# Issuing the self-attention scores of a pair of heads alternately from the two row halves of the array

## What was changed

scores(J) computes both heads of pair J. Its eight records alternate between the lower and the upper 64 rows of the array, each head into a bank of its own. It waits until the exponentials of both heads of the pair before are done. In iteration h, for odd h, it is issued behind transposes(h - 1), where before scores(h + 2) stood ahead of attend and transposes in each iteration. The arithmetic and the orders of the other engines stay the same.

```diff
-            def scores(h):
-                b, p2, lo = h // HEADS, h % HEADS // 2, h % 2 * DH
-                if h >= 2:
-
-                    pe.wait_ge(exp_done, h - 1)
-                if h % HEADS == 0:
+            def scores(J):
+
+                b, p2 = J // PAIRS, J % PAIRS
+                if J >= 1:
+
+                    pe.wait_ge(exp_done, 2 * J)
+                if p2 == 0:
                     pe.wait_ge(q_evac, b * 4 + 4)
                     pe.wait_ge(kv_evac, b * 8 + 8)
                 for t in range(QT):
-                    last = nc.tensor.matmul(bS[h % 2][:, t * S:(t + 1) * S], q[lo:lo + DH, b % 2, p2, t * P:(t + 1) * P],
-                                            k[lo:lo + DH, b % 2, p2, :], start=True, stop=True)
-                last.then_inc(s_done, 1)
+                    for e in range(2):
+                        lo = e * DH
+                        last = nc.tensor.matmul(bS[e][:, t * S:(t + 1) * S], q[lo:lo + DH, b % 2, p2, t * P:(t + 1) * P],
+                                                k[lo:lo + DH, b % 2, p2, :], start=True, stop=True)
+                        if t == QT - 1:
+                            last.then_inc(s_done, 1)
...
             scores(0)
-            scores(1)
             for h in range(NH2):
                 if h < NQKV:
                     project(1, h)
-                if h + 2 < NH2:
-                    scores(h + 2)
                 if h >= 4 and h % 2 == 0:
                     attend(h // 2 - 2)
                 if h >= 1:
                     transposes(h - 1)
+                if h % 2 and h + 1 < NH2:
+                    scores((h + 1) // 2)
```

## What the kernel has to compute

```python
def _attn(xq, xc, Wq, Wk, Wv, Wo, bo):
    B, N, _ = xq.shape
    S = xc.shape[1]
    q = (xq @ Wq).reshape(B, N, HEADS, D_HEAD)
    k = (xc @ Wk).reshape(B, S, HEADS, D_HEAD)
    v = (xc @ Wv).reshape(B, S, HEADS, D_HEAD)
    scale = D_HEAD ** (-0.5)
    scores = jnp.einsum('bnhd,bshd->bhns', q, k) * scale
    attn = jax.nn.softmax(scores, axis=-1)
    out = jnp.einsum('bhns,bshd->bnhd', attn, v).reshape(B, N, HEADS * D_HEAD)
    return out @ Wo + bo
...
x = _attn(_ln(x, g1, b1), _ln(x, g1, b1), Wq1, Wk1, Wv1, Wo1, bo1) + x
x = _attn(_ln(x, g2, b2), context, Wq2, Wk2, Wv2, Wo2, bo2) + x
x = _geglu_ff(_ln(x, g3, b3), Wp, bp, Wf, bf) + x
```

## The kernel as it stood

| | |
|---|---|
| time, median of 3 | 589.93 us (589.25 to 591.03) |
| span of the profiled execution, slowest core | 611.5 us |
| spans of the 8 cores in it | 592.9 to 611.5 us |
| busy: TensorE, VectorE, ScalarE, GpSimd | 80%, 75%, 52%, 45% |
| TensorE at_S, line 880 (scores) | 128 records, 41.5 us busy |
| TensorE, 447 to 478 us | 30.47 us of 31.00 busy, clock 0.81 |
| TensorE, 499 to 558 us | 57.05 us of 59.00 busy, clock 0.79 |
| VectorE maximum, line 1278 | 688 ns each |
| VectorE copy of the transposes, line 1290 | 688 ns each |
| GpSimd normalisation, line 809 | 1047 ns each |
| ScalarE exponential of half a head, line 1145 | 474 ns each |

### Its profile

How to read it: one execution, slowest core, us unless ns; L and a number is a source line. 1 busy time by engine, 2 the same in 40 slices (tenths; PEclk the granted TensorE clock), 3 DMA queues, 4 the chain that set the end, 5 groups by cost and what they waited for, 6 DMA issues and landing times. The chain is left out here.

```text
span 611.5 us, 6044 instructions; the slowest of 8 cores (592.9 to 611.5 us)
## 1 busy us (share of the span) xinstructions
PE 491.1 (80%) x2062; PEld 317.0 (52%) x2062; DVE 458.5 (75%) x474; ACT 316.6 (52%) x689; POOL 277.7 (45%) x201
## 2 busy tenths in 40 slices
PE   2748969959778887786995794777999999999977
PEld 1325546535445554453563563554756566665655
DVE  1039898998999999989899999997345544456553
ACT  4476657557376675655854865730333334342423
POOL 0034575656647746746665655555022332242120
PEclk9858868988897997988898998878688887888888
DMA  6910000000000000000000000000500000000000
GB/s 151 292 58 2 0 2 0 1 0 2 1 0 0 1 1 2 0 0 1 0 1 1 0 2 0 1 0 0 173 0 2 0 1 0 1 2 0 1 0 18
DMA packets 5542, 10.93 MB, mean 18 GB/s; under 512 B 900, under 2 KB 3176, under 8 KB 5416
## 3 DMA queue, kind: packets, MB, share of 16 engines
q1 hardware_dynamic: 5512, 10.54, 5.9%
HBM read 10.28 MB, written 0.26 MB: 17 GB/s over the span
## 5 line engine op out<-in xcount | busy, mean ns | idle before, releaser
L203 POOL TENSOR_TENSOR hs<-hs,Cb 128x960 f32<-128x960 f32 (+1 forms) x96 | 182.6, 1906 | 139.0 <-DVE hs L446 138.5
L446 DVE TENSOR_TENSOR_SCAN hs<-dA,psB 128x960 f32<-128x960 f32 x96 | 184.7, 1924 | 1.6
L604 PE MATMUL psY<-hs,eye 128*128 128x320 f32 (+1 forms) x512 | 170.8, 478 | 4.7 <-POOL hs L203 4.6
L330 ACT ACTIVATE dA<-dt,A 128x319 f32<-128x319 f32 x256 | 121.6, 550 | 44.8 <-DVE dt L413 39.7
L604 PEld LDWEIGHTS psY<-hs,eye 128*128 128x128 f32 x512 | 107.6, 218 | 43.3 <-issue 10.9
L575 PE MATMUL psB<-part,sel 96*128 96x320 bf16 (+2 forms) x336 | 56.1, 288 | 68.6 <-DVE hs L446 61.6
L436 DVE TENSOR_TENSOR psB<-psB,dtu 128x960 f32<-128x960 f32 x96 | 99.0, 1032 | 14.5 <-PE psB L575 14.5
L575 PEld LDWEIGHTS psB<-part,sel 96*128 96x128 bf16 x336 | 32.1, 104 | 103.1 <-DVE hs L446 79.1
L809 POOL TENSOR_TENSOR pr<-pr,rinv 128x512 f32<-128x512 f32 x32 | 33.5, 1047 | 90.5 <-DVE rinv L1284 90.5
L316 ACT ACTIVATE Cb<-psP 128x960 f32<-128x960 f32 (+3 forms) x48 | 40.2, 838 | 25.0 <-PE psP L575 25.0
L1145 ACT ACTIVATE pr<-at_S,nmax 128x256 f32<-128x256 f32 x64 | 29.8, 474 | 29.4 <-DVE nmax L1278 29.4
(11 more groups left out here) (168 smaller groups left out, 622.3 us busy)
## 6 DMA issues: line engine op xcount, KB each, us to landing
cw<-in_cw SPq DMA_DIRECT2D x4, 512.0 KB, 11.5
ip<-in_ip SPq DMA_DIRECT2D x4, 256.0 KB, 8.7
wq<-in_wq SPq DMA_DIRECT2D x2, 512.0 KB, 8.5
wo<-in_wo SPq DMA_DIRECT2D x2, 512.0 KB, 11.2
sel<-in_sel SPq DMA_DIRECT2D x1, 768.0 KB, 10.2
Wop<-in_op SPq DMA_DIRECT2D x4, 128.0 KB
wk<-in_wk SPq DMA_DIRECT2D x1, 512.0 KB, 9.9
wv<-in_wv SPq DMA_DIRECT2D x1, 512.0 KB, 11.2
```

The lines of the kernel that those rows point to most:

```text
L203: nc.gpsimd.tensor_tensor(hs[:, (U * NP + i) % HRING, 0:n, t0:], hs[:, (U * NP + i) % HRING, 0:n, t0:], Cb[:, U % 2, n0:n0 + n, t0:], ALU. ...
L330: last = nc.scalar.activation(dA[:, i % RING, m, 1:T], dt[:, U % 2, h, 1:T], ACT.Exp, scale=A[:, a:a + 1])
L446: nc.vector.tensor_tensor_scan(hs[:, (U * NP + i) % HRING, 0:n].rearrange("p n t -> p (n t)"), dA[:, i % RING, 0:n].rearrange("p n t -> p ...
L604: last = nc.tensor.matmul(psY[h][:, t0:T], eye[:], hs[:, (U * NP + i) % HRING, m, t0:], start=(n0 + m == 0), stop=(n0 + m == NS - 1))
```

## Measured

Change in run time: +1.5%.

The changed kernel takes 599.94 us (median of 4 runs, 598.29 to 600.96), the kernel before 590.48 us on the same chip (median of 4). The medians lie 9.5 us apart. The estimated ratio is 1.0146, with a 95% interval of 1.011 to 1.0183: slower by about 8.6 us (6.5 to 10.8).

The account below looks back on a forecast made before the run. It took TensorE to set the pace before and a ring through VectorE and GpSimd after: +8 for ten plain pairs, -6 gaps, +3 copies, 0 projection pairs, -2 first pairs, so +3 us: 593 us, 8 chances in 10 for 583 to 600.

Parts of the forecast that it names:

- Some 20 us of TensorE work goes: Two-image self-attention: eight score records, row halves side by side, take about 1.3 us in place of 2.5, 16 times.
- The ring at 5.9 to 6.0 us: Self-attention pair: scores 1.34, VectorE's maxima and copies 2.6, reciprocal to GpSimd 0.2, GpSimd 1.04, transposes 0.68, then next scores.
- 5.1 us for a pair before: Kernel before, pair without extra work: two scores, two transposes, one attend, 5.10 us between first scores, TensorE never idle.
- +0.8 a pair: Self-attention pairs without projections: ten of them go from 5.1 to 5.9 us, +8 us in all.
- Pairs with projections come to 7.2, as before.: Four self-attention pairs with projections and two more VectorE copies: 7.2 us (3.0 and 4.2), unchanged.
- The first two pairs, forecast to gain 2 us: First two self-attention pairs, which have no copies: each gains 1 us, -2 us together.
- The gaps that swallow other products, and the copies in the ring, -6 and +3: Last eight pairs: about 6 of 13 us other products fall into gaps; VectorE's copies and residual, ScalarE's key copies cost +3.
- The forecast's way to the other side: Self-attention: gaps swallow more products, granted clock of 0.8 rises with idle time: 582 us; faster by over 0.3%: 0.27.

Follow-up runs that it names:

- the second one of the kernel before: A second profile of the kernel before, no edit, taken because in the first every core spent some stage at a granted clock near 0.75 to 0.80: 592.08 us.

## Afterwards

### Why the prediction was right, and where its size was off

The prediction was 593 us, slower by 3, with a range of 583 to 600; the kernel takes 599.94 us and is slower by 8.6 us (ratio 1.0146, 1.011 to 1.0183). The direction and its reason, freed TensorE work that becomes a wait in a ring, were right. The size was not: nearly three times the forecast, 0.06 us inside the range, so that the range held is luck.

**The main cause.** The scores of a pair now wait behind the transposes of the even head, and both score banks are filled at once. In a pair without projections this closes a ring: scores, maximum, copy, maximum, copy, reciprocal, GpSimd's normalisation, transposes, next scores. It takes 5.61 us, where TensorE's own work took 4.31 us before without a gap. With the scores moved ahead of those transposes and nothing else changed, the kernel took 590.5 us (ratio to the kernel before 0.9957), the pair 4.36 us, and the heads, from first scores to last transposes, 90.9 us instead of 102.4. That VectorE's copies belong to the ring is shown by the run with the reciprocal ahead of them: 5.01 us, one copy of 0.60 less, and 596.6 us in all.

**Three parts, of which two nearly cancel.** The heads took 90.2 us before, on cores at full clock. With a pair's scores waiting for both heads' exponentials, at the old place and with the two halves parted by transposes, they took 98.7, of which up to 3.4 us (an estimate: 20 us at a mean granted clock of 0.83) is a lower clock: this coupling of the two heads costs 5.1 to 8.5 us. With the halves side by side they took 90.9: that gives 4.4 to 7.8 back. (One core at like clock narrows this, as an estimate, to about 6.1 and 5.4.) The place behind the transposes adds 11.5, which makes 102.4. The change as a whole is +12.2 us at full clock.

**"Some 20 us of TensorE work goes."** Right in kind. Eight records take 1.07 us where four took 1.06. The first pair ran so already before, so it is 15 times about 1.06 and not 16 times 1.26: 16 us at full clock. On core 0 TensorE was busy with scores for 34.9 us before and 18.2 with the change, 16.7 less. The time became waits: on core 0 VectorE waited 50.4 us for scores, 11.9 before.

**The ring at 5.9 to 6.0 us.** Right in every link, and slightly too long: 5.61, since it was priced from a core at a granted clock of about 0.8: scores until VectorE starts and transposes took 1.16 and 0.56 us and not 1.34 and 0.68.

**The step that failed: 5.1 us for a pair before.** It was read from the slowest core of the profile, whose granted clock in the attention was about 0.8. VectorE, ScalarE and GpSimd do not slow with TensorE's clock (maximum and copy took 0.69 us in both profiles of the kernel before, the exponential of half a head 0.47, the normalisation 1.05), so a low clock stretches the TensorE-bound kernel before and hardly the ring after. At full clock a pair before is 4.31 us, and the step is +1.3 and not +0.8 a pair. Cores 0, 6 and 7 of that same profile stood at a clock of 1.00 in the attention; core 6 shows 4.30 us for the pair (486.05 to 490.35 us). That the profiled span was 611.5 us beside a measured 589.93 was the warning.

**"Pairs with projections come to 7.2, as before."** The same fault. Before they take 6.0 us at full clock (7.2 at 0.8), with the change 6.86. Over the five pairs of that stretch, core 0, 28.4 became 33.0 us: 4.6 us where 0 was forecast. (A pair is counted here from the scores that are issued in an odd iteration, in both kernels.) The first two pairs, forecast to gain 2 us, gained 0.1 (10.07 and 9.94 us).

**The gaps that swallow other products, and the copies in the ring, -6 and +3.** Together -3 was right. Seven pairs of the second sequence took 40.6 us before and 46.9 after: +6.3, where seven times 1.3 would be 9.1. The stretches of core 0 add up: -0.1, +4.6, +1.3 for the one plain pair, +6.3, and +0.2 from the last scores to the last transposes make the 12.2 us.

**From +12.2 to +8.6.** The sum at full clock is too high for the kernel as timed, since the kernel before did not have its full clock everywhere. On the mean of the eight cores, in the changed kernel's profile and the second one of the kernel before, the change costs 11.4 us in the heads, and the spans are 9.2 us longer. Behind the heads it is 1.0 us shorter: there five cores of the kernel before had a granted clock of 0.97, and all eight of the changed one 1.00 (2.4 GHz). The other 1.2 us lie ahead of the heads, where the program is the same and the cores of one profile differ by over 5 us, so they are not to be put down to the change. On the slowest core of both the heads cost only 8.1 us, because that core of the kernel before spent 10.2 us of them at 0.50 (1.2 GHz): they took 95.0 us there, and 90.2 on a core at full clock.

The forecast's way to the other side was a granted clock that rises with TensorE's idle time. The traces do not bear it out as a rule. On core 6 TensorE was busy 78.4 of 80 us at a mean clock of 0.94 before, and 58.5 of 80 at 0.98 with the change; but core 0 of the kernel before had the same 78.4 of 80 at 1.00. And with only VectorE's reciprocal moved ahead of its copies, TensorE was busy 72.8 of the 97.2 us of the heads, and the clock behind them was about 0.97 on all eight cores, as before the change, and 0.95 in the heads on two. The page "TensorE: Matmul & The Clock Gate" of the Trainium skill, section "HAM oscillation — how this bites in real kernels", says that pauses of TensorE, where they are long enough, bring its clock down. The changed kernel, with more pauses than the kernel before, does not show that. How the grant is decided no run here tells, and none was made for it.

**What stays open.** The run with the scores ahead is 0.4% faster than the kernel before, although its heads take 0.7 us longer at full clock. On seven of its eight cores the heads took 90.9 us, while four cores of the kernel before took 91.8 to 95.0 at a granted clock under 1.00. That fits, but it is one profile of each and not a test. The times of all cores say what kind of gain it is: over its ten runs the mean span of a core was 586.3 us and that of the slowest 588.9, in the kernel before 587.0 and 591.4. So most of the 0.4% is that its cores differ less, and why they do is not shown. No run split the coupling into its two waits, the one for the odd head's exponentials and the place of the odd head's records. Of the two copies in the ring, a run took out only the second, the one just ahead of the even head's reciprocal.

### What to carry to other kernels

Before TensorE work is taken out, write down the ring through the other engines that the new order closes, with every operation that stands between in an in-order queue, copies for older data included; if the ring is longer than TensorE's work was, freed time turns into waits. Issue what refills a buffer ahead of work that depends on the results of the last fill. And price an engine at the clock that the timed runs have: where the profiled span is well above the measured time, read the pair from an undisturbed core.

### What the runs showed of the hardware

Products on the two row halves of the array ran side by side without being issued alternately. In program order 4 records of the lower half and then 4 of the upper, all eight took 1.07 us, exactly as alternating; four alone take 1.06. The kernel before already did so in its first two heads, whose scores stood one behind the other (core 0):

```profile
441.79 1.14 PE L880 MATMUL at_S<-k,q 64*128 64x256 f32 x8 [0.87 <-DVE v L1274]
...
442.86 1.13 PE L864 MATMUL at_R<-XN,wq 128*128 128x256 f32 x4
```

With transposes over the whole array between the halves they ran one after the other (started at 479.85 and 481.49 us in the run with the two heads parted). The Trainium skill, "TensorE: Matmul & The Clock Gate", section "The mechanism", says that products start and end strictly in program order and only weight loads are pulled ahead; by that the order 4 and 4 would, as an estimate, take nearly twice as long as the alternation. These traces differ from it, and the measurement decides. They do not name the half that a record belongs to; what shows the overlap is that the next operation starts 1.07 us after the first of eight records. That the halves can work in parallel, as "TensorEngine Tiling (Array Packing)" of the Trainium skill, section "Key Properties", states of different tiles, the traces confirm with the same 1.07 us.
